# Two reciprocal square roots moved behind the products of the probabilities on GpSimd

## The chip, the cores and the metric

The kernel runs on the 8 cores of one Trainium2 chip, the same program on each, with other inputs. The metric is the device time of the slowest core, in microseconds, as the median of several executions; lower is better.

## What is computed

The reference has two layers over an image of shape (2, 128, 64, 64). After a group norm, the first is a neighbourhood attention block:

```python
y = _ln(x, g1, be1)
y = _na2d(y, qkv_w, qkv_b, rpb, proj_w, proj_b)   # 4 heads of 32, a 7 x 7 window, softmax over 49
y = _ln(y, g2, be2)
y = y @ w1.T + bl1
x = y + r
r = x
y = _ln(x, g3, be3)
y = relu(y @ w2.T + bl2)
y = _ln(y, g4, be4)
y = y @ w3.T + bl3
x = y + r
```

The second is a causal linear attention over 4096 tokens (running sums of k v and k) and a mixture of experts, 2 of 8, each behind a norm. The change touches only the scheduling of the norms g2 and g3 inside the attention stage.

## The kernel before

Four cores share an image. Each computes the first layer for the whole image, in NBLK = 8 bands of 8 rows (512 tokens, T = 4 tiles of 128), and the last stage for 2 bands of its own. The program has four stages: preparation, the attention bands, a pipeline over bands (rest of the first layer and keys of the second), and the own bands' end.

The change is in the attention stage. Work there is counted in steps g = 0 to 63, eight to a band: `m, s = pair(g)`, band m and step s (0 to 7). A step treats one head and four column strips of two half bands. Its parts, each on an engine with its own program:

- TensorE makes the scores (L1034) for two steps at once, at even steps, six steps ahead; transposes the normalised probabilities of step g (`turn`, L1046, four matmuls a step); multiplies with the values every fourth step (`weigh`, L1062). At s = 7 it makes the queries of band m + 2 (L329). At s = 3 it projects the band before (`project`) and at s = 5 applies w1 (`project_w1`, L185), both into bank QP, which the queries use too.
- VectorE, in step g, takes the reciprocal of the sums for step g + 2 (`recip`, L928), adds the bias table to the scores of step g + 4 and takes the minimum (`score`, L919, with two results each), stores the queries at s = 0 (L337), and copies every second transposed product out of PSUM (L908, on ScalarE for the others). Between them stand the norms.
- ScalarE takes the exponentials (L981) three steps ahead and copies.
- GpSimd multiplies the exponentials with the reciprocals (L877, called product s below, of a band's step s). Its order is the loop over g: product first, then what else stands at that step: the addition of the bias row b1 at s = 1 (L886), `second_residual` at s = 3 (L221), the roots `rstd` (L170).

Two norms run beside the bands. Norm 2 of band m - 1, for m = 1 to 6: VectorE samples at s = 4 (L151), gathers mean and variance at s = 5 (L159, L162), GpSimd makes the root rs2 at s = 5, and VectorE applies it at s = 6 in `first_residual` (L214), which signals x1_ready. Norm 3 of band m - 2, from m = 2: sample at s = 3, gather at s = 5, root at s = 6, `offset` on VectorE (L175, minus mean times root) at s = 7; these four steps are the tuple `BEFORE[m]`, which is (0, 1, 2, 4) for the last band. The results of norm 3 are read by ScalarE from band 6 on (`store_xn`, L238), turned by TensorE (L229).

The waits that bind them: a transpose waits for its product (`normed`); the queries wait for x1_ready of band m - 1, since the residual reads bank QP; the residual waits for rs2 and for w1's bank. Each engine takes its instructions in order, so an instruction that waits holds all behind it. Such a wait stands in a helper:

```python
def rstd(pool, k, m):
    done(pool, f"ve{k}", m)
```

Of the kernel before, what the change touches and what calls it, by code (L numbers as in the profile page):

```python
# [34 lines left out]
NBLK = TOK // BLK  # L35
# [17 lines left out]
IN_NA = NBLK - 2  # L53
# [10 lines left out]
def wait(eng, sem, value):  # L64

    if value > 0:
        eng.wait_ge(sem, value)

def build(nc, x, xt, kept, prep, rows, rpb, laT, expw, rw, rb, expb, own, out):  # L70
    ctx = ExitStack()
    with ctx:
# [65 lines left out]
        def done(eng, name, m, n=None):  # L138

            s, each = per[name]  # L140
            wait(eng, s, each * m + (each if n is None else n))
# [3 lines left out]
        def sample(dve, k, m, src, made):  # L145

            d = m % 2
            done(dve, made, m)
            done(dve, f"mv{k}", m - 2)
            for t in range(T):  # L150
                inc(nc.vector.bn_stats(bn[k][:, d, t, :], src[:, tile(t)]), f"stats{k}")  # L151
# [16 lines left out]
        def rstd(pool, k, m):  # L168
            done(pool, f"ve{k}", m)
            inc(nc.gpsimd.tensor_tensor(rs[k][:, m, :], ve[k][:, m % 2, :], halfneg[:], ALU.pow), f"rs{k}")  # L170

        def offset(dve, k, m):

            done(dve, f"rs{k}", m)
            inc(nc.vector.scalar_tensor_tensor(nb[k][:, m, :], mvs[k][:, m % 2, :, 0], -1.0, rs[k][:, m, :], ALU.mult,  # L175
                                               ALU.mult), f"nb{k}")
# [40 lines left out]
        def second_residual(pool, m):  # L217

            done(pool, "x1_ready", m)
            pool.wait_ge(x_shifted, m + 1)  # L220
            inc(nc.gpsimd.tensor_tensor(xT[:, m, :], rT[:, m, :], xT[:, m, :], ALU.add), "x1b_ready")  # L221
# [112 lines left out]
        def store_q(dve, bank, m):  # L334

            dve.wait_ge(q_made, m + 1)
            nc.vector.tensor_scalar(Q[:, m % 2], bank[:].rearrange("p (t q) -> p t q", q=NQ),  # L337
                                    bq[:], None, ALU.add).then_inc(q_ready, 1)
# [37 lines left out]
        def shift_x(m):  # L376

            nc.gpsimd.tensor_tensor(tiled(xT[:, m, :]), tiled(xT[:, m, :]), wide_row("b3"), ALU.add).then_inc(x_shifted, 1)
# [421 lines left out]
        with ExitStack() as mem:  # L800
# [16 lines left out]
            BEFORE = [(3, 5, 6, 7)] * (NBLK - 1) + [(0, 1, 2, 4)]  # L817
# [5 lines left out]
            def earlier_out(eng):  # L823

                for slot in range(VBUFS):
                    eng.wait_ge(v_out[slot], 16 * ((LATE_GROUPS[0] - 1 - slot) // VBUFS + 1))
# [29 lines left out]
            def pair(g):  # L856
                return divmod(g, STRIPS)
# [5 lines left out]
            def row_class(m, t):  # L863
                return 0 if 2 * m + t == 0 else 2 if 2 * m + t == H // QR - 1 else 1

            @block.gpsimd
            def _(pool):
                for g in range(PAIRS):
                    if g == DEEP - 1:

                        earlier_out(pool)
                    if g < DEEP:
                        nc.gpsimd.memset(FR[:, g, :], 0.0).then_inc(frames_zero, 1)
                        pool.wait_ge(frames_zero, g + 1)
                    wait(pool, rec_done, g + 1)
                    wait(pool, p_turned, g - DEEP + 1)
                    nc.gpsimd.tensor_tensor(frames[:, g % DEEP], E[:, g % DEEP],  # L877
                                            erec[:, g % DEEP, :].unsqueeze(2).broadcast_to([P, 2, NK]),
                                            ALU.mult).then_inc(normed, 1)
                    m, s = pair(g)  # L880

                    if m < NBLK - SHIFTED and s == 3:
                        shift_x(SHIFTED + m)
                    if s == 1:
                        nc.gpsimd.tensor_tensor(tiled(rT[:, m, :]), tiled(rT[:, m, :]), wide_row("b1"), ALU.add).then_inc(r_shifted, 1)  # L886
                    if m >= 2 and s == 3:
                        second_residual(pool, m - 2)
                    if 1 <= m <= IN_NA and s == 5:
                        rstd(pool, 2, m - 1)  # L890
                    if m == NBLK - 1 and s == 5:
                        rstd(pool, 4, 0)
                    if m == NBLK - 1 and s == 7:
                        rstd(pool, 2, m - 1)
                        rstd(pool, 5, 0)
                    if m >= 2 and s == BEFORE[m][2]:
                        rstd(pool, 3, m - 2)

            def on_act(g):

                return g % 2 == 0

            def store_pt(eng, g):
                if 0 <= g < PAIRS:
                    wait(eng, p_turned, g + 1)
                    wait(eng, pv_done, (g - PTS) // HEADS + 1)
                    dst, src = PT[:, g % PTS].rearrange("p c t n -> p (c t n)"), PP[g % 2][0:CHK, :]
                    ins = nc.scalar.activation(dst, src, ACT.Copy) if on_act(g) else nc.vector.tensor_copy(dst, src)  # L908
                    ins.then_inc(pt_ready[g % 2], 1)

            @block.vector
            def _(dve):
                def score(g):
                    if g < PAIRS:
                        m, h = g // STRIPS, g % HEADS
                        wait(dve, s_made, g + 1)
                        wait(dve, exp_done, 2 * (g - DEEP + 1))
                        for t in range(2):
                            nc.vector.tensor_tensor_reduce(  # L919
                                S[:, g % DEEP, t, :], SP[h][:, t * NK:(t + 1) * NK],  # L920
                                tab[:, g // HEADS % 2, h, row_class(m, t), :], 1.0, 3.0e38,
                                ALU.add, ALU.min, smin[:, g % DEEP, t:t + 1]).then_inc(scored, 1)

                def recip(g):
                    if g < PAIRS:
                        wait(dve, exp_done, 2 * (g + 1))
                        wait(dve, normed, g - DEEP + 1)
                        nc.vector.reciprocal(erec[:, g % DEEP, :], esum[:, g % DEEP, :]).then_inc(rec_done, 1)  # L928

                for g in range(LEAD["score"]):  # L930
                    score(g)
                    if g == 1:
                        store_q(dve, QP, 1)
                    if g < LEAD["recip"]:
                        recip(g)
                earlier_out(dve)
                for g in range(PAIRS):
                    m, s = pair(g)
                    recip(g + LEAD["recip"])
                    score(g + LEAD["score"])  # L940
                    if s == 0 and 1 <= m < NBLK - 1:
                        wait(dve, s_made, STRIPS * m)
                        store_q(dve, QP, m + 1)
                    if not on_act(g - LAG["pt"]):
                        store_pt(dve, g - LAG["pt"])

                    if m >= 2 and s == BEFORE[m][0]:
                        sample(dve, 3, m - 2, rT[:, m - 2], "x1_ready")
                    if 1 <= m <= IN_NA and s == 4:
                        sample(dve, 2, m - 1, QP, "p_made")  # L950
                    if 1 <= m <= IN_NA and s == 5:
                        gather(dve, 2, m - 1)
                    if m == NBLK - 1:
                        if s == 4:
                            stats(dve, 4, 0, QP, "u_turned")
                        if s == 5:
                            stats(dve, 2, m - 1, PROJECTED, "p_made")
                        if s == 6:
                            layer_end(dve, QP, 0)
                        if s == 7:  # L960
                            stats(dve, 5, 0, xT[:, 0], "t0_ready")
                    if m >= 2 and s == BEFORE[m][1]:
                        gather(dve, 3, m - 2)
                    if 1 <= m <= IN_NA and s == 6:
                        first_residual(dve, QP, m - 1)
                    if m >= 2 and s == BEFORE[m][3]:
                        offset(dve, 3, m - 2)
                for g in range(PAIRS, PAIRS + LAG["pt"]):
                    if not on_act(g - LAG["pt"]):
                        store_pt(dve, g - LAG["pt"])  # L970
                first_residual(dve, PROJECTED_W1, NBLK - 2)
# [852 lines left out]
```

## Time and profile before

| | |
|---|---|
| Median of 3 runs | 283.16 us (282.68 to 283.66) |
| Profiled execution, its own time | 284.68 us |
| Span of its slowest core (core 1) | 282.9 us |
| Spans of the cores | 275.5 to 282.9 us |
| TensorE busy | 225.5 us (80% of the span) |
| VectorE busy | 201.8 us (71%) |
| ScalarE busy | 166.4 us (59%) |
| GpSimd busy | 150.2 us (53%) |
| Preparation | to about 66 us |
| Attention bands | about 66 to 175 us |
| A middle band (TensorE's scores at 121.03 to those at 133.99) | 12.96 us, TensorE busy 12.44 |

A span goes from a core's first instruction to its last. Busy time is an average over stages with different limits; for the change it is the band's own order that counts. In rows, PE is TensorE's matmul, PEld its weight load, DVE VectorE, ACT ScalarE and POOL GpSimd.

### The profile page before, as it was taken

How to read it: one execution, taken by the hardware profiler on the slowest of the kernel's cores; microseconds unless marked ns; L12 is line 12 of the kernel's file. 1: busy time of each engine (PE TensorE's matmuls, PEld its weight loads, DVE VectorE, ACT ScalarE, POOL GpSimd, SP SyncE). 2: the span in 40 equal slices, each digit the busy share in tenths (PEclk: the TensorE clock that was granted, in tenths of full speed). 3: DMA queues.
4: the chain of work that ended last, by engine and by line, in shares of the span. 5: the costliest groups of instructions: out<-in, count | busy, mean ns of one | idle time of the engine just before them, and what ended most of it. 6: DMA issues, size and time to landing. Idle time of an engine off the chain costs nothing. (4 is left out here: it accounts for less than half of the span.)

```text
span 282.9 us, 9099 instructions; the slowest of 8 cores (275.5 to 282.9 us)
## 1 busy us (share of the span) xinstructions
PE 225.5 (80%) x3173; PEld 168.4 (60%) x3173; DVE 201.8 (71%) x1027; ACT 166.4 (59%) x504; POOL 150.2 (53%) x195
## 2 busy tenths in 40 slices
PE   0040639797999999999999997977999967898994
PEld 0040417574768686777768775657888754854331
DVE  0730499873777888988989975795687763776984
ACT  0000337895998677686769872936788654444553
POOL 5000398495975859577585973554445550021443
PEclk9999999999999999999999999995999999999987
DMA  7992036925243222260000000000000000000002
GB/s 194 281 286 50 13 47 129 242 77 134 84 122 83 83 86 83 83 138 11 2 5 6 3 2 2 2 1 0 1 3 0 0 2 0 3 0 0 1 0 75
DMA packets 23113, 16.54 MB, mean 58 GB/s; under 512 B 4199, under 2 KB 21660, under 8 KB 23068
## 3 DMA queue, kind: packets, MB, share of 16 engines
q1 hardware_dynamic: 21600, 15.86, 21.8%
q8 instruction: 25, 0.41, 0.6%
q10 hardware_dynamic: 1468, 0.11, 0.3%
q14 instruction: 20, 0.16, 0.2%
HBM read 12.11 MB, written 4.31 MB: 58 GB/s over the span
## 5 line engine op out<-in xcount | busy, mean ns | idle before, releaser
L170 POOL TENSOR_TENSOR rs<-ve,halfneg 128x4 f32<-128x4 f32 x32 | 33.0, 1030 | 50.1 <-DVE ve L162 49.9
L981 ACT ACTIVATE E<-S,smin 128x140 f32<-128x140 f32 x128 | 51.1, 403 | 6.1 <-DVE smin L919 5.2
L877 POOL TENSOR_TENSOR FR<-E,erec 128x280 f32<-128x280 f32 x64 | 40.9, 654 | 6.4 <-DVE erec L928 6.1
L1046 PE MATMUL PP<-keep,FR 128*112 128x128 f32 x256 | 37.5, 279 | 3.7 <-DVE PT L908 2.2
L919 DVE CUSTOM_DVE_ANT_0 S<-SP,tab 128x140 f32<-128x140 f32 x128 | 32.9, 295 | 4.5 <-PE SP L1034 4.5
L1046 PEld LDWEIGHTS PP<-keep,FR 128*112 128x112 f32 x256 | 26.7, 133 | 13.9 <-issue 7.3
L908 ACT ACTIVATE PT<-PP 112x512 f32<-112x512 f32 x32 | 18.9, 592 | 16.9 <-PE PP L1046 16.7
L1034 PE MATMUL SP<-KEY,Q 32*32 32x140 f32 x1024 | 23.0, 287 | 1.9 <-PEq L381 1.1
L981 ACT ACTIVATION_READ_ACCUMULATOR E<-S,smin 128x1 f32 x128 | 24.4, 191 | 0.0
L908 DVE COPY PT<-PP 112x512 f32<-112x512 f32 x32 | 21.9, 685 | 0.0
L514 POOL TENSOR_TENSOR rT<-xT,wide_rows 128x512 f32<-128x512 f32 x8 | 11.2, 1411 | 15.1 <-ACT wide_rows L580 15.1
L1034 PEld LDWEIGHTS SP<-KEY,Q 32*32 32x32 f32 x1024 | 13.8, 103 | 8.9 <-issue 6.5
L1062 PE MATMUL OP<-PT,V 112*32 112x64 f32 x1024 | 17.6, 220 | 1.3 <-issue 1.3
L580 ACT ACT_TABLE_LOAD x1 | 1.3, 1283 | 28.9 <-issue 28.9
L1062 PEld LDWEIGHTS OP<-PT,V 112*32 112x32 f32 x1024 | 15.1, 110 | 4.1 <-issue 3.9
L928 DVE RECIPROCAL erec<-esum 128x2 f32<-128x2 f32 x64 | 10.2, 160 | 9.1 <-ACT E L981 8.9
L1431 POOL TENSOR_TENSOR half<-prod 128x256 f32<-128x256 f32 x8 | 5.8, 726 | 15.3 <-ACT prod L1469 15.3
L238 ACT ACTIVATE att<-rT,nb,rs 128x128 f32<-128x128 f32 x32 | 13.6, 483 | 0.0
L524 POOL TENSOR_TENSOR trs<-tve,halfneg 128x4 f32<-128x4 f32 x8 | 9.2, 1146 | 7.3 <-DVE tve L700 7.1
L1425 POOL TENSOR_TENSOR rs<-ve,halfneg 128x4 f32<-128x4 f32 x2 | 2.0, 1009 | 19.8 <-DVE ve L1545 19.8
L280 DVE SCALAR_TENSOR_TENSOR xT<-Z,rs,xT 128x128 f32<-128x128 f32 x28 | 7.9, 345 | 5.9 <-PE Z L185 4.2
L159 DVE BATCH_NORM_AGGREGATE mvs<-bn 128x2 f32<-128x6 f32 x128 | 11.8, 156 | 0.0
(307 smaller groups left out, 597.1 us busy)
## 6 DMA issues: line engine op xcount, KB each, us to landing
V<-values SPq DMA_DIRECT2D x72, 56.0 KB
att<-in_x SPq DMA_DIRECT2D x4, 512.0 KB, 7.4
xT<-in_xt SPq DMA_DIRECT2D x4, 512.0 KB, 14.8
values<-vtok SPq DMA_DIRECT2D x9, 224.0 KB, 3.0
tab<-bias_table SPq DMA_DIRECT2D x8, 210.0 KB
bias_table<-far SPq DMA_DIRECT2D x3, 210.0 KB
EW<-in_expw SPq DMA_DIRECT2D x1, 512.0 KB
out<-oT SPq DMA_DIRECT2D x4, 128.0 KB, 1.8
```

The costliest lines, as they stand in the source:

```text
L159: inc(nc.vector.bn_aggr(mvs[k][:, d, t, :], bn[k][:, d, t, :]), f"mv{k}")
L170: inc(nc.gpsimd.tensor_tensor(rs[k][:, m, :], ve[k][:, m % 2, :], halfneg[:], ALU.pow), f"rs{k}")
L238: inc(nc.scalar.activation(xn[:, m % 2, tile(t)], rT[:, m, tile(t)], ACT.Identity, bias=nb[3][:, m, t:t + 1], scale=rs[3][:, m, t:t + 1]), ...
L514: nc.gpsimd.tensor_tensor(tiled(rT[:, m, :]), tiled(xT[:, m, :]), wide_row("scale"), ALU.mult).then_inc(xs_ready, 1)
L877: nc.gpsimd.tensor_tensor(frames[:, g % DEEP], E[:, g % DEEP], erec[:, g % DEEP, :].unsqueeze(2).broadcast_to([P, 2, NK]), ALU.mult).then_ ...
L908: ins = nc.scalar.activation(dst, src, ACT.Copy) if on_act(g) else nc.vector.tensor_copy(dst, src)
L919: nc.vector.tensor_tensor_reduce(S[:, g % DEEP, t, :], SP[h][:, t * NK:(t + 1) * NK], tab[:, g // HEADS % 2, h, row_class(m, t), :], 1.0, ...
L928: nc.vector.reciprocal(erec[:, g % DEEP, :], esum[:, g % DEEP, :]).then_inc(rec_done, 1)
L981: nc.scalar.activation(E[:, g % DEEP, t, :], S[:, g % DEEP, t, :], ACT.Exp, bias=smin[:, g % DEEP, t:t + 1], scale=-1.0, accum_out=esum[:, ...
L1034: ins = mm(SP[h][j * NQ:(j + 1) * NQ, t * NK:(t + 1) * NK], Q[hs, m % 2, t * STRIPS + s, :], KEY[hs, r0:r0 + KR, s * QC:s * QC + KC], star ...
L1046: ins = nc.tensor.transpose(PP[g % 2][0:CHK, at:at + P], FR[:, g % DEEP, (2 * t + c) * CHK:(2 * t + c + 1) * CHK], ident)
L1062: ins = mm(OP[hs, 2 * NQ * s:2 * NQ * (s + 1)], V[:, m + c, s, hs], PT[:, (HEADS * n + h) % PTS, c, :, j * NQ:(j + 1) * NQ], start=c == 0, ...
```

## The change

```diff
--- before.py
+++ after.py
@@ GpSimd's loop over the steps @@
-                    if 1 <= m <= IN_NA and s == 5:
+                    if 1 <= m <= IN_NA and s == 7:
                         rstd(pool, 2, m - 1)
+                    if m >= 3 and s == 0:
+                        rstd(pool, 3, m - 3)
                     if m == NBLK - 1 and s == 5:
                         rstd(pool, 4, 0)
                     if m == NBLK - 1 and s == 7:
                         rstd(pool, 2, m - 1)
                         rstd(pool, 5, 0)
-                    if m >= 2 and s == BEFORE[m][2]:
+                    if m == NBLK - 1 and s == BEFORE[m][2]:
                         rstd(pool, 3, m - 2)
@@ VectorE's loop over the steps @@
-                    if m >= 2 and s == BEFORE[m][3]:
+                    if m >= 3 and s == 1:
+                        offset(dve, 3, m - 3)
+                    if m == NBLK - 1 and s == BEFORE[m][3]:
                         offset(dve, 3, m - 2)
```

IN_NA is 6. The root of norm 2 is issued behind the product of step 7 instead of step 5, in bands 1 to 6. The root of norm 3 is issued behind the product of step 0 of the next band instead of step 6, for bands 2 to 6 as they issued it; its offset on VectorE goes from step 7 to step 1 of the next band. In the last band everything stays as it was, with the root and the offset for band 4 ahead of it.

## Rows read from the trace of the kernel before

**Rows 1.** Spans of the cores: span, mean granted clock of TensorE.
```profile
core 1: 282.9 us, clock 0.975
...
core 7: 280.0 us, clock 0.980
```
**Rows 2.** Waits, 75 to 190 us, core 1: total, times, longest.
```profile
POOL rs L170 <- DVE ve L162: 30.4, 12, 3.4
...
PEld PP L1046 <- POOL FR L877: 6.6, 15, 0.9
```
**Rows 3.** Order of time, TensorE, bands 1 and 4: start, duration, instruction, count.
```profile
92.42 0.73 PE L1034 MATMUL SP<-KEY,Q 32*32 32x140 f32 x32
93.08 1.08 PE L1046 MATMUL PP<-keep,FR 128*112 128x128 f32 x8
94.00 1.16 PE L329 MATMUL QP<-Y,WQ 128*128 128x256 f32 x4
...
130.97 0.72 PE L1034 MATMUL SP<-KEY,Q 32*32 32x140 f32 x32
131.62 1.44 PE L1046 MATMUL PP<-keep,FR 128*112 128x128 f32 x8
132.90 1.16 PE L329 MATMUL QP<-Y,WQ 128*128 128x256 f32 x4
```
**Rows 4.** Order of time, GpSimd, band 4; in brackets idle time and releaser.
```profile
122.71 0.65 POOL L877 TENSOR_TENSOR FR<-E,erec 128x280 f32<-128x280 f32 x1 [0.25 <-DVE erec L928]
123.32 1.29 POOL L221 TENSOR_TENSOR xT<-rT,xT 128x512 f32<-128x512 f32 x1
124.57 1.26 POOL L877 TENSOR_TENSOR FR<-E,erec 128x280 f32<-128x280 f32 x2
129.13 1.01 POOL L170 TENSOR_TENSOR rs<-ve,halfneg 128x4 f32<-128x4 f32 x1 [3.30 <-DVE ve L162]
130.12 0.65 POOL L877 TENSOR_TENSOR FR<-E,erec 128x280 f32<-128x280 f32 x1
130.73 1.01 POOL L170 TENSOR_TENSOR rs<-ve,halfneg 128x4 f32<-128x4 f32 x1
131.71 1.87 POOL L877 TENSOR_TENSOR FR<-E,erec 128x280 f32<-128x280 f32 x3
```
**Rows 5.** Order of time, VectorE, band 4.
```profile
122.97 0.16 DVE L928 RECIPROCAL erec<-esum 128x2 f32<-128x2 f32 x1
...
125.83 0.17 DVE L928 RECIPROCAL erec<-esum 128x2 f32<-128x2 f32 x1 [0.37 <-ACT E L981]
...
127.98 0.15 DVE L928 RECIPROCAL erec<-esum 128x2 f32<-128x2 f32 x1
...
128.88 0.17 DVE L162 TENSOR_SCALAR ve<-mvs 128x4 f32<-128x4 f32 x1
...
131.14 1.13 DVE L214 SCALAR_TENSOR_TENSOR rT<-QP,rs,rT 128x128 f32<-128x128 f32 x4 [0.41 <-PE QP L185]
...
132.68 0.31 DVE L175 SCALAR_TENSOR_TENSOR nb<-mvs,rs 128x4 f32<-128x4 f32 x1
```
**Rows 6.** Order of time, VectorE, GpSimd and TensorE, band 5.
```profile
144.48 1.13 DVE L214 SCALAR_TENSOR_TENSOR rT<-QP,rs,rT 128x128 f32<-128x128 f32 x4 [0.77 <-PE QP L185]
144.69 1.87 POOL L877 TENSOR_TENSOR FR<-E,erec 128x280 f32<-128x280 f32 x3
...
145.88 1.16 PE L329 MATMUL QP<-Y,WQ 128*128 128x256 f32 x4
...
146.02 0.56 DVE L175 SCALAR_TENSOR_TENSOR nb<-mvs,rs 128x4 f32<-128x4 f32 x1
```
**Rows 7.** Order of time, TensorE, end of band 6.
```profile
159.38 0.63 PE L229 MATMUL QP<-keep,att 128*128 128x128 f32 x4 [0.38 <-ACT att L238]
```
**Rows 8.** Busy time by stretch, core 1, then core 7; behind POOL the granted clock.
```profile
195.00:200.00 5.00, 5.00 (x29) 5.00 (x29) 1.96 (x13) 3.26 (x8) 1.73 (x3) 0.58 0.00 0
...
195.00:200.00 5.00, 5.00 (x35) 4.92 (x34) 2.17 (x14) 3.65 (x9) 2.27 (x3) 0.76 0.00 0
```

## The prediction

> **What bounds the kernel now.** I read the spans of the cores first, then the table of waits over the bands, then TensorE's order of time, and last GpSimd's and VectorE's beside it. The slowest core of the profiled execution is core 1 at 282.9 us, the eighth ends 2.9 us earlier [rows 1]. In the attention bands two entries of the waits matter [rows 2]: GpSimd stands 30.4 us in all in front of its reciprocal square roots, waiting for VectorE's variances, and TensorE's weight loads for the transposes of the probabilities wait 6.6 us for GpSimd's products. The first is idle time of an engine that isn't the bound. But GpSimd works in order, and behind that standing root lie products whose inputs have been there for long: the question is whether TensorE reaches a product before GpSimd has got through its queue.
>
> In band 4 it does [rows 3, 4]. GpSimd ends the product of step 5 at 125.8 and waits for the variance until 129.13. Root of norm 2, product 6, root of norm 3 and product 7 follow back to back, and product 7 ends near 132.36. TensorE starts the pair of transposes 6 and 7 at 131.62, and they take 1.44 us. In band 1, where no root of norm 3 stands between the products, the same eight transposes take 1.08 [rows 3]. From the scores of step 6 to the queries of step 7 it is 132.90 - 130.97 = 1.93 us in band 4 and 94.00 - 92.42 = 1.58 in band 1: a loss of 0.35 us. The pattern is there five times, in bands 2 to 6 (1.43, 1.43, 1.44, 1.43, 1.43 us for the eight). All the rest of TensorE's order in a band is close to gapless, so what it loses here it doesn't get back.
>
> **The change, part by part.** No instruction is added or taken away; there is no DMA on GpSimd's queue in this stage, and SP's is untouched. Six roots of norm 2 go behind product 7, five roots of norm 3 behind product 0 of the next band, five offsets of VectorE from step 7 to step 1 of the next band.
>
> Products 6 and 7: their reciprocals are issued at 125.83 and 127.98 [rows 5]. So product 6 runs from about 126.0 to 126.7, product 7 from 128.2 to 128.8 (0.65 us each, as product 6 in rows 4). TensorE asks for them at 131.62 and, half of 1.08 later, at 132.16: 3 us of cover. Gain of the wait: 0.35 us a band.
>
> Root of norm 2: its variance is written at 128.88 + 0.17 = 129.05, and it started at 129.13. Product 7 is done at 128.8, so the root keeps its place and ends at 130.14. Its reader, the first residual of VectorE, starts at 131.14 once TensorE has made its bank [rows 5]: cover 1.0 us, cost nothing. If product 7 came so late that the cover was gone, each further microsecond would cost one.
>
> Root of norm 3: behind product 0 (130.1 to 130.8) it starts at 130.73 and ends at 131.74, the very place it has now. Its reader, the offset, is moved to step 1 of the next band, at about 122.97 + 12.96 (a band) - 0.35 = 135.6, 3.8 us later. Cost nothing. Product 1 behind it starts at 131.7 at the earliest or with its reciprocal; it now stands third in the run of 1.87 us that begins at 131.71 [rows 4], so it isn't later.
>
> Offset of norm 3 on VectorE: 0.31 us at 132.68, where GpSimd is busy with a product [rows 5]. In band 5 it took 0.56 us from 146.02, to 146.58, and GpSimd's three products that began at 144.69 end at 146.56 [rows 6]. So the offset, which reads two SBUF operands, ends where GpSimd's running instruction does. The Trainium skill ("SBUF — State Buffer", on the port pair that VectorE and GpSimd share) says that the pair is locked for a whole instruction and the other engine blocks. By that rule, the trace agrees. In its new place the offset comes at 122.97 [rows 5], under product 3, which runs 122.71 to 123.35 [rows 4]: it would end near 123.4 and push VectorE back by 0.33 us (bounds: 0.16 us, an uncovered instruction of this size being the 0.17 of the variance in rows 5, and the 1.29 us of the addition behind product 3 on top). I take 0.33, as it falls under the same kind of product as now. VectorE then stands 0.37 us before reciprocal 6 and 0.41 before the residual [rows 5]; that cover swallows it. At step 7, VectorE gets 0.24 us back. Cost nothing.
>
> What is late next: the queries also wait for the first residual. In band 4 it ends at 131.14 + 1.13 = 132.27; with some 0.08 us for the signal (129.05 to 129.13 above) that is 132.35, ahead of the new start 132.55. Full gain. In band 5 the residual starts 0.36 us later than the pattern, at 144.48, for a reason that the trace doesn't show, and ends at 145.61 [rows 6]. The queries started at 145.88; they could now start at 145.53, and get 145.69. Gain 0.19.
>
> Band 6 has no queries. After transpose 7, TensorE turns the normalised rows and waits 0.38 us for ScalarE [rows 7], which hangs on transpose 6 and not on 7. The gain is turned into a longer wait: nothing.
>
> **Sum:** bands 2, 3, 4 give 3 x 0.35, band 5 gives 0.19, bands 1 and 6 nothing: 1.24 us, bounds 0 (the residual holds the queries everywhere) and 5 x 0.35 = 1.75. The profiled execution took 284.68 us (span 282.9 and 1.8 around it), 1.5 above the median of the runs; against it the forecast is 283.4, and against the median of 283.16 it is 281.9 us, 0.44% less. A measurement of this kernel can tell about 0.3%, or 0.85 us, from no change.
>
> **Rivals.**
> A, the forecast, 281.9 us: chance 0.60. For it speaks that band 1 already runs with these gaps and is 0.35 us shorter at the same place.
>
> B, the wait moves to the residual or to VectorE's queue: VectorE has more work in bands 2 to 5 than in band 1, with only 0.78 us of idle time between the queries and the residual. If the residual ends 0.35 us later than I reckon, the queries start where they do now. Time 283.1. Against it: the margin of 0.2 us in band 4. Chance 0.13.
>
> C, the granted clock favours the kernel: from 195 to 200 us it was 0.58 on core 1 and 0.76 on core 7, both busy all the time [rows 8]; that is a stretch at 1.2 GHz, after TensorE had idled, which is longer on core 1. The same program thus ends up to 2.9 us apart [rows 1], 0.9 of it (5 x 0.18) in these rows. A shift of the band stage can move where such stretches fall. If the slowest core has less of it: 281.9 - 1.5 = 280.4. Chance 0.11.
>
> D, the clock goes the other way, a longer stretch at 1.2 GHz on the slowest core: 281.9 + 1.5 = 283.4, between 282.8 and 284.8. Chance 0.10.
>
> E, slower: the offset misses product 3 and falls under the addition behind it (1.29 us, rows 4). That is decided by some 0.35 us: it has to start after 123.3 instead of 122.97. VectorE is then 1.62 us late, of which 0.78 is covered; the residual ends at 133.11, the queries start at 133.19 instead of 132.90, +0.29 in bands 3 and 4; +0.45 in band 5, where the residual is late already; +0.32 in band 6, where VectorE's copy of the probabilities keeps transpose 3; -0.35 in band 2, which has no moved offset. Together +1.0: 284.2. Against it: product 3 starts 0.25 us after its reciprocal and the offset 0.5 us after it, both bound to the same instruction. The Trainium skill's rule on the lock is what would make this happen; chance 0.06, by the rows.
>
> **How the numbers follow.** Faster by over 0.3% (under 282.3): C and nearly all of A, 0.67. Within 0.3%: the rest of A, B and most of D, 0.23. Slower (over 284.0): E and a part of D, 0.10. The range 280.4 to 283.5 holds A with its bounds, B, C and the middle of D, and leaves out some 2 in 10.
>
> **What would show it.** Right: the eight transposes of steps 6 and 7 take 1.08 us in bands 2 to 6; the product 6 starts right behind its reciprocal and GpSimd waits for the variance behind product 7, at the same distance to TensorE as now; bands 2 to 4 last 12.6 instead of 12.97 us, band 5 some 12.8, and TensorE's wait for ScalarE in band 6 grows to 0.7. Wrong: transposes at 1.08 but a gap ahead of the queries (B), an offset of over 0.6 us (E), or bands shortened as said and a total that doesn't follow, with another granted clock after 190 us (C, D).

## The result and the profile after

The changed kernel takes 282.13 us in the median against 283.12 us before, measured side by side; the ratio is 0.9967, 95% interval 0.9954 to 0.9979. That is 0.33% less, or 0.93 us, between 0.6 and 1.3. In many executions the cores of one die ran at a lower granted clock and took longer; the ratios leave those out, and where too few others were left, a kernel is judged by its bands on a core at full clock.

The spans, and TensorE's order of time in the changed kernel (core 1, bands 4 to 6):

```profile
core 1: 280.8 us, clock 0.988
```
```profile
131.19 0.72 PE L1038 MATMUL SP<-KEY,Q 32*32 32x140 f32 x32
131.85 1.08 PE L1050 MATMUL PP<-keep,FR 128*112 128x128 f32 x8
...
132.77 1.16 PE L329 MATMUL QP<-Y,WQ 128*128 128x256 f32 x4
145.61 1.23 PE L329 MATMUL QP<-Y,WQ 128*128 128x256 f32 x4
159.19 0.63 PE L229 MATMUL QP<-keep,att 128*128 128x128 f32 x4 [0.72 <-ACT att L238]
```

The eight transposes of steps 6 and 7 take 1.08 us instead of 1.44 [rows 3], and from the scores to the queries it is 1.58 us, as in band 1. The wait for ScalarE at the end of band 6 has grown from 0.38 [rows 7] to 0.72: there the gain is lost.

GpSimd beside it, band 4:

```profile
126.30 0.65 POOL L877 TENSOR_TENSOR FR<-E,erec 128x280 f32<-128x280 f32 x1 [0.25 <-PE PP L1050]
128.42 0.65 POOL L877 TENSOR_TENSOR FR<-E,erec 128x280 f32<-128x280 f32 x1 [1.48 <-DVE erec L930]
129.35 1.01 POOL L170 TENSOR_TENSOR rs<-ve,halfneg 128x4 f32<-128x4 f32 x1 [0.27 <-DVE ve L162]
130.34 0.65 POOL L877 TENSOR_TENSOR FR<-E,erec 128x280 f32<-128x280 f32 x1
130.95 1.01 POOL L170 TENSOR_TENSOR rs<-ve,halfneg 128x4 f32<-128x4 f32 x1
```

Products 6 and 7 now run in the time in which GpSimd used to stand in front of the root [rows 4], 3.7 and 3.2 us earlier against the queries (126.30 and 128.42 to 132.77; before, 130.12 and 131.71 to 132.90). The releaser that the first line names, TensorE, isn't what it waited for: reciprocal 6 ends at 126.05 + 0.17 = 126.22. The root of norm 2 starts 3.42 us ahead of the queries at 132.77; before, it was 3.77 ahead of those at 132.90, and it is 0.86 us ahead of the w1 matmuls (at 130.21 and 129.99) in both, so it hasn't moved. The product that now follows it is that of step 0 of the next band. In the waits the same work shows under another name:

```profile
POOL FR L877 <- DVE erec L930: 17.0, 18, 1.7
...
POOL rs L170 <- DVE ve L162: 11.8, 11, 3.4
...
PEld PP L1050 <- POOL FR L877: 4.5, 9, 0.9
```

GpSimd waits 11.8 us for variances where it waited 30.4 [rows 2]; most of the difference is now spent waiting for reciprocals (17.0 us, 3.6 before). TensorE's weight loads wait 9 times for products instead of 15. VectorE:

```profile
123.19 0.40 DVE L175 SCALAR_TENSOR_TENSOR nb<-mvs,rs 128x4 f32<-128x4 f32 x1
```
```profile
144.34 1.13 DVE L214 SCALAR_TENSOR_TENSOR rT<-QP,rs,rT 128x128 f32<-128x128 f32 x4 [0.77 <-PE QP L185]
```

The offset takes 0.40 us at step 1. The late residual of band 5 [rows 6] is as late as it was: 144.34 - 132.77 = 11.57 us after the queries of band 4, before 144.48 - 132.90 = 11.58.

The bands, from one start of queries to the next, the last to the turning of the rows:

| us | band 2 | 3 | 4 | 5 | 6 | sum |
|---|---|---|---|---|---|---|
| before | 12.97 | 12.97 | 12.96 | 12.98 | 13.50 | 65.38 |
| after | 12.63 | 12.62 | 12.62 | 12.84 | 13.58 | 64.29 |
| after - before | -0.34 | -0.35 | -0.34 | -0.14 | +0.08 | -1.09 |

The last two belong together: in band 5 the queries start 0.14 us earlier but take 1.23 us instead of 1.16, so counted by their ends band 5 gains 0.07 and band 6 nothing. 1.09 us in the bands stand beside 0.93 (0.6 to 1.3) in the whole.

### The profile page after: what moved, and what is told of

It reads as the page before. It is cut to its first block and busy times, and to the rows that moved or that the text cites. A ratio compares the mean times of both kernels' runs of the same rounds, so it can differ in the third digit from the quotient of the medians.

```text
span 280.8 us, 9099 instructions; the slowest of 8 cores (276.3 to 280.8 us)
## 1 busy us (share of the span) xinstructions
PE 223.7 (80%) x3173; PEld 168.9 (60%) x3173; DVE 200.8 (72%) x1027; ACT 166.2 (59%) x504; POOL 150.5 (54%) x195
## 5 line engine op out<-in xcount | busy, mean ns | idle before, releaser
L1050 PE MATMUL PP<-keep,FR 128*112 128x128 f32 x256 | 36.4, 278 | 3.0 <-DVE PT L910 2.2
L747 PE MATMUL KP<-mom,keep 128*128 128x2 f32 x2 | 0.6, 350 | 15.4 <-DVE mom L621 15.4
L362 PEld LDWEIGHTS VP<-WV,Y 128*112 128x112 f32 x72 | 9.7, 191 | 4.3 <-issue 4.1
```

Of the source, the lines that this page charges most:

```text
L362: ins = nc.tensor.matmul(bank[0:CHK, tile(n)], Yflat[:, j * CHK:(j + 1) * CHK], WV[:], start=True, stop=True)
L1050: ins = nc.tensor.transpose(PP[g % 2][0:CHK, at:at + P], FR[:, g % DEEP, (2 * t + c) * CHK:(2 * t + c + 1) * CHK], ident)
```

## The experiments

Each is measured by the sum above ("the bands"), on a core that ran at a granted clock of 1.00 there, and by the whole where the runs give it. The 65.38 of before and the 64.29 of after are the references. The experiments are numbered e1 to e10; what stands indented is what was expected ahead of the run.

### Each root alone

e1: only the root of norm 3 and its offset move; against the changed kernel:

```diff
-                    if 1 <= m <= IN_NA and s == 7:
+                    if 1 <= m <= IN_NA and s == 5:
                         rstd(pool, 2, m - 1)
```

> The root of norm 2 stays at step 5, only the root of norm 3 and its offset move. My theory (the loss is that product 7 stands behind the root of norm 3): the root of norm 2 starts where it does, products 6 and 7 follow it back to back, product 7 ends about 1 us earlier than before, at 131.4 in band 4, and the eight transposes take 1.08 us. The whole gain of the change, about 1.0 us against before (ratio 0.9965). Rival (the gain comes from product 6 and 7 being made ahead of the variance, so the move of root 2 matters): no gain or under 0.3 us.

Measured: ratio to before 0.9956 (0.9923 to 0.9989), the bands 64.24 us on core 1 and 64.28 on core 4. The whole gain is there. The move of root 2 brings nothing.

e2: only the root of norm 2 moves; against the kernel before:

```diff
-                    if 1 <= m <= IN_NA and s == 5:
+                    if 1 <= m <= IN_NA and s == 7:
                         rstd(pool, 2, m - 1)
```

> Only the root of norm 2 moves, to step 7; the root of norm 3 stays at step 6. My theory: root 3 now waits for its variance at 129.5 ahead of product 7, product 7 ends at about 131.2, and root 2 comes behind it and ends at 132.2, so that the first residual starts at 132.3 instead of 131.1 and the queries at 133.5 instead of 132.9: about +0.6 us in each of bands 2 to 5, slower by 2.4 to 2.8 us in all (285.7), nothing in band 1. Rival (the roots' readers have time, only the products count): the transposes take 1.08 us and the kernel is faster by 1.0 us as with the change.

Measured, core 2, band 3: GpSimd, VectorE and TensorE in order of time.

```profile
116.71 1.02 POOL L170 TENSOR_TENSOR rs<-ve,halfneg 128x4 f32<-128x4 f32 x1 [2.88 <-DVE ve L162]
117.69 0.65 POOL L877 TENSOR_TENSOR FR<-E,erec 128x280 f32<-128x280 f32 x1
118.31 1.01 POOL L170 TENSOR_TENSOR rs<-ve,halfneg 128x4 f32<-128x4 f32 x1
119.29 0.66 POOL L877 TENSOR_TENSOR FR<-E,erec 128x280 f32<-128x280 f32 x1
119.45 1.13 DVE L214 SCALAR_TENSOR_TENSOR rT<-QP,rs,rT 128x128 f32<-128x128 f32 x4 [1.64 <-POOL rs L170]
120.72 1.23 PE L329 MATMUL QP<-Y,WQ 128*128 128x256 f32 x4 [0.91 <-DVE rT L214]
```

The first root here is norm 3's, the second norm 2's: root, product 7, root. The residual starts as root 2 ends, and TensorE stands 0.91 us before the queries. There is no ratio of the whole for this kernel. On core 7 the bands take 13.68, 13.77, 13.76, 14.13 and 13.68 us, 69.02 in all and 3.6 more than before: 0.7 to 0.8 us in each of bands 2 to 4 where I had said 0.6, 1.15 in band 5, whose residual is late already, and 0.18 in band 6. Core 2, shown here, takes 69.30; the rest is band 4, 14.02 us there and up to 15.02 on core 4, because TensorE stands once more in it for a reason that the trace doesn't show. So the mechanism holds and was priced too low. The rival is out: root 2 may stand behind product 7 only because root 3 has left its place ahead of it.

### A spare root between products 6 and 7

The same lines in both kernels, with a tile `spare` for a result that nothing reads:

```diff
+                    if 2 <= m <= IN_NA and s == 6:
+                        nc.gpsimd.tensor_tensor(spare[:, m, :], vec[:, 0:T], halfneg[:], ALU.pow)
                     if m == NBLK - 1 and s == 5:
                         rstd(pool, 4, 0)
```

e5, in the kernel before:

> The kernel before with one spare root (1.01 us) on GpSimd at step 6 of bands 2 to 6, behind product 6 and ahead of the root of norm 3; its result is read by nothing. Theory (what stands between products 6 and 7 costs TensorE one for one once product 7 is late): the eight transposes take 1.43 + 0.98 = 2.4 us, each of bands 2 to 5 is longer by 0.98 us and band 6 by some 0.6 behind the wait for ScalarE: 4.5 us slower, 287.7. Rival (the idle time that GpSimd has in front of the roots absorbs it): within 0.5 us of before.

Measured: 287.8 and 287.1 us against 282.9 and 283.4 of before on the same chip, +4.3. TensorE's waits for product 7 in bands 4 and 5, core 0:

```profile
134.75 0.65 PE L1049 MATMUL PP<-keep,FR 128*112 128x128 f32 x4 [1.12 <-POOL FR L878]
148.70 0.65 PE L1049 MATMUL PP<-keep,FR 128*112 128x128 f32 x4 [1.11 <-POOL FR L878]
```

From the one to the other it is 13.95 us instead of 12.97: the root's 0.98 us, in full. The bands on core 0 take 69.71 us, 4.3 more than before. Two cores are left out of this: band 4 took 15.72 us on core 6 and 14.37 on core 1, where the others took 13.93 to 13.96. TensorE stood there with no cause that the trace shows, 1.62 us on core 6. Such a pause of some cores, always in band 4, is in several of these traces, in that of e2 too, and not in that of before.

e6, in the changed kernel:

> The changed kernel with the same spare root at the same place, behind product 6. Theory (there it falls into GpSimd's idle time ahead of the variance: product 6 ends at 126.9 and product 7's reciprocal comes at 128.2 in band 4): the transposes stay at 1.08 us and the kernel is as the changed one, 282.1. Rival (any work more on GpSimd in the band costs time): 3 us or more slower than the changed one.

GpSimd, core 5, products 6 and 7 of band 4 and what stands between and behind them:

```profile
124.72 0.65 POOL L878 TENSOR_TENSOR FR<-E,erec 128x280 f32<-128x280 f32 x1 [0.27 <-PE PP L1053]
125.33 1.01 POOL L895 TENSOR_TENSOR spare<-keep,halfneg 128x4 f32<-128x4 f32 x1
126.84 0.65 POOL L878 TENSOR_TENSOR FR<-E,erec 128x280 f32<-128x280 f32 x1 [0.50 <-DVE erec L933]
127.78 1.01 POOL L171 TENSOR_TENSOR rs<-ve,halfneg 128x4 f32<-128x4 f32 x1 [0.28 <-DVE ve L163]
```

Measured: 282.28 us, in a single execution; the order is product 6, the spare root, 0.50 us still idle, product 7. The bands take 64.23 us. The transposes stay at 1.09 us. The same instruction at the same place in the order costs a band 0.98 us in one kernel and nothing in the other.

### The offset's place, and the port

e8: the offset back at step 7, the root behind product 0 all the same:

```diff
-                    if m >= 3 and s == 1:
-                        offset(dve, 3, m - 3)
-                    if m == NBLK - 1 and s == BEFORE[m][3]:
+                    if m >= 2 and s == BEFORE[m][3]:
                         offset(dve, 3, m - 2)
```

> The changed kernel with the offset of norm 3 back at step 7 of the same band, the root staying behind product 0 of the next one. Theory (root 3 ends at 132.0 in band 4 of the changed kernel, ahead of the offset at 132.9, so that the offset's move brings nothing): bands of 12.62 us and 64.3 us from the queries of band 1 to the turning at the end of band 6, as with the change. Rival (the offset would wait for the root at step 7 and push the storing of the queries): bands over 12.8 us.

Measured: bands of 12.62, 12.63, 12.61 and 12.83 us, 64.27 in all, and 281.56 us for the whole in a single execution. The offset's move is worth nothing here.

e3: the offset at step 2, ahead of the copy, so that it meets GpSimd's longest addition:

```diff
                     score(g + LEAD["score"])
+                    if m >= 3 and s == 2:
+                        offset(dve, 3, m - 3)
...
-                    if m >= 3 and s == 1:
-                        offset(dve, 3, m - 3)
```

> The changed kernel with the offset of norm 3 at step 2, ahead of the copy, where GpSimd is in its 1.29 us addition. Theory (the offset, with two SBUF operands, can't run before GpSimd's running instruction has ended): it takes about 1.1 us in bands 3 to 5, ends with the addition, VectorE is late by that, and the kernel loses about 0.3 us in each of bands 3 to 6 against the changed one: about 283.1 in all. Rival (the operand port costs nothing, the 0.31 and 0.56 us had another cause): the offset takes 0.16 to 0.3 us, the kernel runs as the changed one, 282.1.

Core 5, GpSimd's addition and VectorE's offset:

```profile
134.71 1.28 POOL L221 TENSOR_TENSOR xT<-rT,xT 128x512 f32<-128x512 f32 x1
134.88 1.14 DVE L175 SCALAR_TENSOR_TENSOR nb<-mvs,rs 128x4 f32<-128x4 f32 x1
```

The offset took 1.13 to 1.15 us in bands 3 to 6 and ended with the addition (136.02 and 135.99). So its operands wait out GpSimd's addition, as they waited out its products in the rows of before. In the last band it met a root of GpSimd instead:

```profile
160.02 1.01 POOL L170 TENSOR_TENSOR rs<-ve,halfneg 128x4 f32<-128x4 f32 x1 [0.81 <-PE PP L1050]
160.44 0.16 DVE L175 SCALAR_TENSOR_TENSOR nb<-mvs,rs 128x4 f32<-128x4 f32 x1
```

There it took 0.16 us, in the middle of the root, and on the other seven cores as well; with GpSimd idle it takes 0.15 to 0.17. So a running root doesn't hold it back. And the price was wrong: the bands take 64.25 us, as with the change; the whole, 0.9978 (0.994 to 1.0016), can't tell. VectorE reached the residual with no idle time left in front of it, and not later: the lateness of 1.14 - 0.16 = 1.0 us was covered.

### The other wait of the band

TensorE's order of time has one more gap in each band: the transposes of step 1 wait 0.37 us for VectorE's copy of the transposed product 7 of the band before, which stands behind the storing of the queries. VectorE itself waits 0.55 us for those queries. The changed kernel, core 1, the two groups of transposes in band 5:

```profile
134.51 0.65 PE L1050 MATMUL PP<-keep,FR 128*112 128x128 f32 x4
...
135.53 0.62 PE L1050 MATMUL PP<-keep,FR 128*112 128x128 f32 x4 [0.37 <-DVE PT L910]
```

e4: in the changed kernel the copy and the storing change places:

```diff
+                    if not on_act(g - LAG["pt"]):
+                        store_pt(dve, g - LAG["pt"])
                     if s == 0 and 1 <= m < NBLK - 1:
                         wait(dve, s_made, STRIPS * m)
                         store_q(dve, QP, m + 1)
-                    if not on_act(g - LAG["pt"]):
-                        store_pt(dve, g - LAG["pt"])
```

> The changed kernel, with VectorE's copy of the transposed product 7 ahead of the storing of the queries at step 0, where VectorE waits 0.55 us for the queries. Theory (the 0.37 us that TensorE waits for this copy at step 1 of bands 1 to 6 are lost time like those of the change): up to 6 x 0.37 = 2.2 us faster than the changed kernel, 279.9; the wait for the copy is gone. Rival (VectorE is close behind TensorE, so the wait comes back at the residual or the queries): under 1 us.

Measured: ratio to before 0.9837 (0.978 to 0.989); the bands on core 4 take 61.42 us, 2.87 less than with the change alone. VectorE at the turn of band 3 to 4:

```profile
117.42 0.68 DVE L910 COPY PT<-PP 112x512 f32<-112x512 f32 x1
118.05 0.75 DVE L337 TENSOR_SCALAR Q<-QP,bq 128x512 f32<-128x512 f32 x1
```

The copy fills the wait, and the queries are stored when they were anyway. Bands 2 to 4 fall from 12.62 to 12.04 to 12.06 us, by 0.57, which is more than the 0.37 of the wait: the profile shows idle time only from the modelled end of the matmuls ahead of it. The four transposes in front of the gap are listed with 0.65 us and the four behind it with 0.62, together 1.27, where eight in one run take 1.08; these 0.19 us are the rest.

e7: the same exchange in the kernel before:

> The kernel before with VectorE's copy ahead of the storing of the queries, as in e4, so that e4 against it is the change itself on a faster base. Theory (both waits are on TensorE's order, one after the other, so their gains add): bands 2 to 5 take 12.4 us against 12.05 in e4, and the kernel is about 2.9 us faster than before and 1.1 slower than e4. Rival (the faster TensorE meets product 7 earlier, while the variance hangs on VectorE and ScalarE, so the wait for product 7 grows): transposes of 1.6 to 2.0 us and bands of 12.6 to 12.9, and the change is worth more on this base.

TensorE, core 4, band 4 of this kernel, then the same place of e4:

```profile
128.53 1.44 PE L1046 MATMUL PP<-keep,FR 128*112 128x128 f32 x8
129.81 1.16 PE L329 MATMUL QP<-Y,WQ 128*128 128x256 f32 x4
```
```profile
127.90 1.09 PE L1050 MATMUL PP<-keep,FR 128*112 128x128 f32 x8
```

Measured: the bands take 62.56 us, 2.82 less than before and 1.14 more than in e4. The wait for product 7 is 0.35 us here too. So the gains of the two waits add, and the change is worth much the same on either base, 1.14 and 1.09 us of the bands. There is no figure for the whole of this kernel.

### The late residual of band 5

e9: eight small memsets on VectorE, one to a step of band 0, in the changed kernel:

```diff
                     score(g + LEAD["score"])
+                    if m == 0:
+                        nc.vector.memset(spare[:, s:s + 1], 0.0)
```

> The changed kernel with eight small memsets on VectorE, one to each step of band 0, read by nothing. They tell what delays the first residual of band 5 by 0.36 us. Theory (it hangs on the place in VectorE's stream of instructions, as a fetch would): the delay leaves band 5 or moves to another instruction, and the distance from the w1 matmuls to the residual in band 5 falls from 1.5 to 1.15 us as in the other bands. Rival (it hangs on the time or on data of band 5): 1.5 us as before.

Core 0, the w1 matmuls and the residual of band 5:

```profile
142.08 1.12 DVE L215 SCALAR_TENSOR_TENSOR rT<-QP,rs,rT 128x128 f32<-128x128 f32 x4
```
```profile
140.94 1.06 PE L186 MATMUL QP<-WPZ,att 128*128 128x128 f32 x8
```

The distance is 1.14 us, in every other band 1.15 or so, and it had been 1.50. VectorE's order a little ahead of it tells where the delay went, first in this kernel, then at the same place of the changed one (core 1):

```profile
140.40 0.17 DVE L931 RECIPROCAL erec<-esum 128x2 f32<-128x2 f32 x1
140.89 0.30 DVE L922 CUSTOM_DVE_ANT_0 S<-SP,tab 128x140 f32<-128x140 f32 x1 [0.33 <-ACT E L988]
```
```profile
142.29 0.17 DVE L930 RECIPROCAL erec<-esum 128x2 f32<-128x2 f32 x1
142.44 0.30 DVE L921 CUSTOM_DVE_ANT_0 S<-SP,tab 128x140 f32<-128x140 f32 x1
```

With the memsets, VectorE pauses 0.33 us between the reciprocal and the score, on all eight cores and in band 5 alone; without them there is no such pause. The releaser named, ScalarE's exponential, had ended at 140.23 + 0.40 = 140.63. The residual then follows with no idle time, so the pause is paid out of the 0.41 us that VectorE otherwise waits there.
e10: both together, the change with the copy first and the memsets:

> The version of e4 (the change and the copy ahead of the storing of the queries) with the eight memsets of e9. Theory (the 0.36 us in front of band 5's residual hang on the place in VectorE's stream): band 5 falls from 12.27 to about 12.05 us like the others, 0.2 us under e4, and 1.4 to 1.6% under the kernel before. Rival (on the faster base the residual of band 5 has another hold): band 5 stays at 12.27.

Measured: ratio to before 0.9833 (0.9812 to 0.9854), the lowest of all; the bands of core 1 take 12.05, 12.06, 12.05, 12.05 and 12.93 us, 61.14 in all. Band 5 has lost the 0.2 us. In the whole this can't be told from e4's 0.9837.

## Why the prediction came out as it did

**What bounds the band.** Shown. Product 7 stood behind the root of norm 3, and each microsecond ahead of it cost one (e5: 0.98 for 0.98), until GpSimd's idle time in front of the variance is made to hold the products (e6: nothing for the same root). One sentence on the way was wrong: TensorE's order in a band was not otherwise close to gapless. A gap at step 1 was worth 0.57 us a band (e4), more than the 0.35 of this one. It left the forecast alone, as the gains of the two add (e7).

**Products 6 and 7, 0.35 us a band.** Bands 2 to 4 gained 0.34, 0.35 and 0.34. The forecast's 3 x 0.35 stands.

**Root of norm 2, cost nothing.** It started at the same distance from the w1 matmuls, and e1 shows that its move isn't needed for the gain. What I did not say is how much its place hangs on the other move: alone it costs 3.6 us of the bands (e2).

**Root of norm 3 and the offset, cost nothing.** Right. The offset took 0.40 us where I had reckoned some 0.4; VectorE's pause before reciprocal 6 shrank as said, and e8 has the same time with the offset in its old place.

**Band 5, 0.19 us.** This term failed in size. The queries started 0.14 us after the residual's end (145.47 to 145.61) where I took 0.08 from the passage of a variance to GpSimd, and then ran 1.23 us instead of 1.16, as the queries of e2 do that wait for their residual. By ends the band gained 0.07. With the delay moved off the residual (e9, e10) the band gains all of it.

**Band 6, nothing.** Right: the wait for ScalarE went from 0.38 to 0.72 us.

**The sum.** 1.24 us forecast, 1.09 to 1.10 in the bands. Of the missing 0.14, 0.12 is band 5. The whole gave 0.93, with an interval that holds both. The forecast time was 281.9 us, the measured 282.13.

**The rivals.** B, the wait moved to the residual, happened in band 5 alone, in part. E had the right mechanism and the wrong price: under the addition the offset does take 1.14 us, but the bands didn't lengthen (e3). E reckoned with 1.6 us of lateness and 0.78 of cover; the run had 1.0 of lateness, and all of it was covered, so there was more cover than that. The longer case wasn't tried. C and D: the spans of the cores before lie 7.4 us apart (275.5 to 282.9), not the 2.9 that C takes from two of them. The two profiled executions differ by 282.9 - 280.8 = 2.1 us in their slowest core, and only 1.1 of it lies in the bands. Part of the rest is clock at the end. Core 1, granted clock behind GpSimd, after:

```profile
195.00:200.00 5.00, 5.00 (x30) 5.00 (x30) 1.92 (x12) 3.46 (x8) 1.73 (x3) 0.62 0.00 0
...
266.00:276.00 10.00, 9.12 (x24) 3.45 (x22) 9.75 (x33) 6.41 (x25) 5.88 (x10) 1.00 0.04 14
```

and before:

```profile
266.00:276.00 10.00, 9.58 (x21) 3.63 (x20) 8.78 (x30) 5.68 (x21) 5.25 (x9) 0.81 0.00 1
```

From 266 us on, core 1 had 0.81 of the clock before, between its two levels of 1.2 and 2.4 GHz, with TensorE busy nearly all the time ahead of it, and all of the clock after; in the stretch from 195 us it was much alike, 0.58 [rows 8] and 0.62. One execution of each kernel would have given the change twice its worth.

## What to carry to other kernels

On an engine that works in order, look not at how long it idles but at what stands behind the instruction it idles on, and whether the bounding engine comes for that before the queue is through. Moving two instructions whose readers have time is worth what the bounding engine waited, and no more; a pair of moves can depend on each other, as here, where the one that brings nothing in company costs 3.6 us alone. Once one such wait is found, the next gap in the bounding engine's order is worth a look at once: exchanging two neighbours on VectorE gave 2.9 us, more than twice the change.

## What the runs showed of the hardware

- A VectorE instruction with two SBUF operands (128x4, 0.16 us alone) ended with the GpSimd product or addition that was running, each time that it met one: 0.31, 0.40 and 0.56 us under products, 1.14 under an addition of 1.28. Under a GpSimd root of 1.01 us it took 0.16 us (e3, last band, all eight cores). The Trainium skill states in "SBUF — State Buffer", section "SBUF: two separate sides", that the port pair is locked for a whole instruction; the trace agrees for products and additions, and not for the root. VectorE's residual, which reads one operand from PSUM, kept its 0.34 us a piece beside GpSimd's work.
- A delay of 0.36 us before one VectorE instruction, in band 5, moved up to an earlier one (0.33 us) when eight instructions were added in band 0.
- The idle time that the profile shows in front of TensorE understates a gap: 0.37 us shown, 0.57 us gained by closing it, as the same eight transposes are listed with 1.27 us in two groups and with 1.08 in one.
